# Layer 4's keys and values worked out inside layer 3, and its input statistics taken by halves

## The edit

- Layer 4's keys (`keys(3, 0)`) and value rows (`value_rows3`) are computed at tile 1 of layer 3's attention. Before, the keys were computed in the tail of that attention and the value rows in layer 3's router.
- GpSimd writes the eight value blocks into a buffer of eight (BL3) in place of one of two. Five are written in layer 3's attention, behind the normalisations of units 3 to 7, and three after `split_input2`.
- `project_values(3)` runs as units 0 to 2 ahead of the last batch of layer 3's `front`, and as units 3 to 7 between `front` and `router`. They take the place of 11 and 16 filling matmuls; six more in front of layer 4's attention go too.
- The stage of layer 4's input statistics has two parts of eight tiles. The first is worked out within the second round of layer 3's experts, whose loop on VectorE is written out. The second follows the experts, and its shifts come at tile 1 of layer 4's attention.
- Layer 4's attention on TensorE waits for the experts' last sum in X.

```diff
-PARTS = [[(0, TPB), (TPB, T)] if stage == 4 else [(0, T)] if stage % 2 == 0 else ...
+PARTS = [[(0, TPB), (TPB, T)] if stage == 4 else [(0, T // 2), (T // 2, T)] if stage == 6 else [(0, T)] if stage % 2 == 0 else ...
...
+        BL3 = under("BL3", 2 * (B * NK + 1), B * 2 * 8 * NK, F32)
...
@@ sync @@
                     sp.wait_ge(p_mm, PREP0[4])
+                    sp.wait_ge(gk_done, B)
...
@@ tensor @@
+            def value_rows3():
+
+                mm(PS[:, 4, 0:B * NK], AW[0:CD, P:2 * P], CT[:, :], start=True, stop=True).then_inc(p_mm, 1)
...
-            def project_values(l):
+            def project_values(l, first=0, units=None):
...
                 if l == 3:
-                    pe.wait_ge(e_mul, SLOT0[3])
+                    pe.wait_ge(upd_done, 3 * T)
...
-                for u in range(B * HALVES[l]):
+                for u in range(first, B * HALVES[l] if units is None else units):
...
                 if l == 3:
                     pe.wait_ge(gk_done, B)
+                    pe.wait_ge(e_mul, SLOT0[3])
+                    pe.wait_ge(e_acc, DOWN2 + B)
...
-                fill({2: 12, 3: 6}.get(l, 0), 7)
+                fill({2: 12}.get(l, 0), 7)
...
+                    if l == 2 and isinstance(t, int) and t == 1:
+                        keys(3, 0)
+                        value_rows3()
+                    if l == 2 and isinstance(t, int) and t == lag:
+                        pe.wait_ge(p_ev, values_made(3))
...
                 for b in range(B):
-                    if b == B - 1:
-                        fill({0: 6, 1: 7, 2: 11, 3: 3}[l], 2)
+                    if b == B - 1 and l == 2:
+                        project_values(3, 0, 3)
+                    elif b == B - 1:
+                        fill({0: 6, 1: 7, 3: 3}[l], 2)
...
                 if l == 2:
-                    fill(16, 2)
                     pe.wait_ge(r_count, 2)
...
-                    pe.wait_ge(p_ev, values_made(3))
+                    pe.wait_ge(p_ev, PREP0[4])
...
                 front(l)
-                if l < 3:
+                if l == 2:
+                    project_values(3, 3)
+                if l < 2:
                     prep(l + 1, lambda: router(l))
...
-                if l < 3:
+                if l < 2:
                     project_values(l + 1)
...
@@ gpsimd @@
+            def block3(u):
+
+                pool.wait_ge(p_mm, PREP0[3])
                 pool.wait_ge(p_ev, values_made(3))
...
+                w, b, hf = 8 * NK, u // 2, u % 2
+                g.tensor_tensor(BL3[:, u * w:(u + 1) * w].rearrange("p (h k) -> p h k", k=NK),
+                                KV[:, 1, b * NK:(b + 1) * NK].unsqueeze(1).to_broadcast([P, 8, NK]),
+                                headmask[:, 8 * hf:8 * hf + 8].unsqueeze(2).to_broadcast([P, 8, NK]), ALU.mult).then_inc(vb_ready, 1)
...
                         normalise(t, ph, hf)
+                        if l == 2 and isinstance(t, int) and 3 <= 2 * t + hf < 8:
+                            block3(2 * t + hf - 3)
...
                 if l == 2:
                     split_input2()
+                    for u in range(5, 2 * B):
+                        block3(u)
...
@@ vector @@
-                if l == 2:
-                    variances(4, 1)
+                if l >= 2:
+                    variances(2 * l, 1)
                     return
...
-                        if l == 2 and isinstance(t, int) and t == 1 and hf == 0:
-                            shifts(2, 1)
+                        if l >= 2 and isinstance(t, int) and t == 1 and hf == 0:
+                            shifts(l, 1)
...
-                with dve.Fori(0, B // 2) as r:
+                for r in range(B // 2):
                     for m in range(2 * N):
                         gated(2 * r, m)
                         if m == N:
                             outputs(2 * r, 0)
+                        if r and m == 1:
+                            variances(6, 0)
+                        if r and m == 3:
+                            shifts(3, 0)
                     outputs(2 * r, 1)
```

More of the change, by code:

```diff
@@ L80 @@
 TWICE = (3, 4, 7)
-PARTS = [[(0, TPB), (TPB, T)] if stage == 4 else [(0, T)] if stage % 2 == 0 else [(0, T - TPB), (T - TPB, T)] for stage in range(8)]
+PARTS = [[(0, TPB), (TPB, T)] if stage == 4 else [(0, T // 2), (T // 2, T)] if stage == 6 else [(0, T)] if stage % 2 == 0 else [(0, T - TPB), (T - TPB, T)] for stage in range(8)]
 PART0 = [sum(len(p) for p in PARTS[:stage]) for stage in range(8)]
@@ L115, in fused_decoder_kernel @@
         assert 3 * WCOLS[3] <= 8 * (B * NK + 1) + 8 * (2 * PADV + 2 * KMAX) and 3 * WCOLS[3] <= B * 16 * KMAX
+        BL3 = under("BL3", 2 * (B * NK + 1), B * 2 * 8 * NK, F32)
+        assert 2 * (B * NK + 1) + B * 2 * 8 * NK <= 8 * (B * NK + 1) + 8 * (2 * PADV + 2 * KMAX)
         KV = sb("KV", [P, 8, B * NK + 1])
@@ L266, in fused_decoder_kernel @@
         block = ctx.enter_context(nc.Block())
-        VB3 = VB[:, :, :].rearrange("p j n -> p (j n)")
         def gview(l):
@@ L343, in keys_between @@
         def keys_between(l, t, hf):
-            if l == 3:
+            if l >= 2:
                 return []
@@ L509, in keys @@
                         pe.wait_ge(aw_in[l], 16)
+                    if l in (1, 2):
                         pe.wait_ge(sub_ready, UNIT0[l] - 1)
@@ L513, in keys @@
                     pe.wait_ge(mask_made, 1)
-                mm(PS[:, j % 2, 0:B * NK], AW[0:CD, j * P:(j + 1) * P], (CTM if l == 2 else CT)[:, :], start=True, stop=True).then_inc(p_mm, 1)
+                mm(PS[:, 6 if l == 3 else j % 2, 0:B * NK], AW[0:CD, j * P:(j + 1) * P], (CTM if l == 2 else CT)[:, :], start=True, stop=True).then_inc(p_mm, 1)
             def prep(l, between):
@@ L554, in prep @@
                        start=True, stop=True).then_inc(p_mm, 1)
-                if l == 3:
-                    between()
-            def project_values(l):
+            def value_rows3():
+                mm(PS[:, 4, 0:B * NK], AW[0:CD, P:2 * P], CT[:, :], start=True, stop=True).then_inc(p_mm, 1)
+            def project_values(l, first=0, units=None):
                 n0 = values_made(l)
@@ L585, in project_values @@
                             for n, (j, col) in enumerate(ws):
-                                lhs = VB[:, j, col:col + m] if l < 3 else VB3[:, col:col + m]
+                                lhs = VB[:, j, col:col + m] if l < 3 else BL3[:, u * 8 * NK + P * c:u * 8 * NK + P * c + m]
                                 op = mm(acc, lhs, AW[:, w0 + j * P:w0 + (j + 1) * P], start=(n == 0), stop=(n == len(ws) - 1 and not bias))
@@ L1032, in keys, with value_rows3 @@
                 act.wait_ge(p_mm, PREP0[l] + j + 1)
-                take(l, KV[:, j, 0:B * NK], PS[:, j % 2, 0:B * NK], bk).then_inc(p_ev, 1)
+                take(l, KV[:, j, 0:B * NK], PS[:, 6 if l == 3 else j % 2, 0:B * NK], bk).then_inc(p_ev, 1)
+            def value_rows3():
+                act.wait_ge(p_mm, values_made(3))
+                take(3, KV[:, 1, 0:B * NK], PS[:, 4, 0:B * NK], bv).then_inc(p_ev, 1)
             def prep(l):
@@ L1079, in first_blocks, with project_values @@
                     blocks(l, 0, hf)
-            def project_values(l):
+            def project_values(l, first=0, units=None):
                 n0, H = values_made(l), HALVES[l]
-                for u in range(B * H):
+                for u in range(first, B * H if units is None else units):
                     b, hf, bank_ = u // H, u % H, value_bank(u)
@@ L1157, in body @@
                             q_out(t + 1, nxt)
+                        if l == 2 and hf == 0 and isinstance(t, int) and t == 1:
+                            keys(3, 0)
+                            value_rows3()
+                        if l == 3 and hf == 0 and isinstance(t, int) and t == 3:
+                            act.wait_ge(shift_ready, shifts_before(l) + 2)
                         if hf:
@@ L1177, in front @@
                 for b in range(B):
+                    if l == 2 and b == B - 1:
+                        project_values(3, 0, 3)
                     act.wait_ge(f_xt, B * l + b + 1)
@@ L1362, in prep @@
                                         BM4[:, :].unsqueeze(2).to_broadcast([P, 4, NK]), ALU.mult).then_inc(gk_done, 1)
-            def blocks3():
+            def block3(u):
+                pool.wait_ge(p_mm, PREP0[3])
                 pool.wait_ge(p_ev, values_made(3))
[L1367 to L1374, removed]
+                w, b, hf = 8 * NK, u // 2, u % 2
+                g.tensor_tensor(BL3[:, u * w:(u + 1) * w].rearrange("p (h k) -> p h k", k=NK),
+                                KV[:, 1, b * NK:(b + 1) * NK].unsqueeze(1).to_broadcast([P, 8, NK]),
+                                headmask[:, 8 * hf:8 * hf + 8].unsqueeze(2).to_broadcast([P, 8, NK]), ALU.mult).then_inc(vb_ready, 1)
             def attention(l):
@@ L1537, in _ @@
                 powers(2 * l, 0)
-                if l == 2:
-                    powers(4, 1)
```

(5 more changed lines are left out.)

## The program it belongs to

```python
x = x + _L2_xattn_ref(_layernorm(x, axis=-1), ctx_768, L2_xattn_g_norm, ...)
x = x + _L2_ffn_ref(_layernorm(x, axis=-1), L2_ffn_gate_w, ...)
x = x + _L3_xattn_ref(_layernorm(x, axis=-1), ctx_768, L3_xattn_wq, ...)
x = x + _L3_ffn_ref(_layernorm(x, axis=-1), L3_ffn_ln_gamma, ...)

def _L3_xattn_ref(x, y, wq, bq, wk, bk, wv, bv, wo, bo):
    N_HEADS = 16; HEAD_DIM = 8
    ...
    q = x @ wq.T + bq
    k = y @ wk.T + bk          # y is the context: it does not depend on x
    v = y @ wv.T + bv
    ...
    score = jnp.einsum('bhqd,bhkd->bhqk', q, k) * scale
    attn = jax.nn.softmax(score, axis=-1)
    out = jnp.einsum('bhqk,bhkd->bhqd', attn, v)
    out = out.transpose(0, 2, 1, 3).reshape(B, SQ, E)
    return out @ wo.T + bo
```

## Baseline

| what | value |
| --- | --- |
| time, median of 3 runs | 959.66 us (956.81 to 962.23) |
| the profiled execution's own time | 970.19 us |
| its span | 968.4 us |
| busy PE / DVE / ACT / POOL | 858.0 / 574.6 / 448.4 / 392.6 us |
| chain that ended last | PE 58%, issue 12%, DVE 12%, POOL 8%, ACT 6%, DMA 3% |
| mean granted TensorE clock | 0.939 |

### Profiler output for the unedited kernel

How to read it: one execution, slowest core, us unless ns; L and a number is a source line. 1 busy time by engine, 2 the same in 40 slices (tenths; PEclk the granted TensorE clock), 3 DMA queues, 4 the chain that set the end, 5 groups by cost and what they waited for, 6 DMA issues and landing times.

```text
span 968.4 us, 17100 instructions
## 1 busy us (share of the span) xinstructions
PE 858.0 (89%) x5373; PEld 680.6 (70%) x5373; DVE 574.6 (59%) x1437; ACT 448.4 (46%) x1094; POOL 392.6 (41%) x412
## 2 busy tenths in 40 slices
PE   8899999999979986899969997899899984799990
PEld 5778886999867762456838776577667763499990
DVE  2298884555408948232189998434389887455544
ACT  5655555666535521523536664332456641144430
POOL 1444443111013443736635556320444440567751
PEclk9999999999989976699999999899999997799996
DMA  9700000000021000124240000000200005221115
GB/s 314 254 7 0 0 1 1 2 0 0 1 93 70 1 1 20 46 72 144 67 151 2 0 0 1 1 1 0 98 1 1 1 7 136 31 35 30 44 37 142
DMA packets 32506, 43.87 MB, mean 45 GB/s; under 512 B 3858, under 2 KB 24628, under 8 KB 31938
## 3 DMA queue, kind: packets, MB, share of 16 engines
q1 hardware_dynamic: 27842, 35.12, 11.4%
q0 software_dynamic: 4608, 8.02, 3.4%
HBM read 29.34 MB, written 15.25 MB: 46 GB/s over the span
## 4 chain that ended last, share of the span: by engine, by line
PE 58%; issue 12%; DVE 12%; POOL 8%; ACT 6%; DMA 3%; POOLq 0%; DVEq 0%; SPq 0%; ACTq 0%
PE PS L667 8%; PE PS L960 5%; PE PS L636 4%; PE PS L587 4%; PE PS L814 3%; POOL slots L1504 3%; PE PS L645 3%; POOL PR L1388 2%; PE PS L501 2%; PE PS L895 2%; PE PS L943 2%; PE PS L944 2%; PE PS L945 2%; PE PS L793 2%; PE PS L792 2%
## 5 line engine op out<-in xcount | busy, mean ns | idle before, releaser
L1388 POOL TENSOR_TENSOR PR<-PR,RI 128x616 f32<-128x616 f32 (+1 forms) x112 | 137.0, 1223 | 206.5 <-DVE RI L1670 206.5
L667 PE MATMUL PS<-VW,PT 128*128 128x128 f32 (+5 forms) x1120 | 153.5, 285 | 16.9 <-ACT PT L1116 8.1
L667 PEld LDWEIGHTS PS<-VW,PT 128*128 128x128 f32 (+2 forms) x1120 | 135.8, 194 | 38.1 <-issue 12.2
L1116 ACT ACTIVATE PT<-PS 128x512 f32<-128x512 f32 x112 | 66.8, 596 | 126.5 <-PE PS L650 126.5
L1642 DVE TENSOR_REDUCE MX<-PS 128x8 f32<-128x616 f32 (+1 forms) x112 | 88.8, 793 | 55.3 <-PE PS L636 45.9
L636 PE MATMUL PS<-G,XTB 128*128 (+3 forms) x320 | 100.7, 438 | 2.7 <-DVE PR L1653 2.7
L1130 ACT ACTIVATE PR<-PR 128x616 f32<-128x616 f32 (+1 forms) x112 | 81.1, 724 | 31.4 <-DVE PR L1653 24.8
L1659 DVE TENSOR_REDUCE RS<-PR 128x8 f32<-128x616 f32 (+1 forms) x112 | 88.7, 792 | 10.1 <-ACT PR L1130 6.3
L2026 DVE TENSOR_TENSOR HS<-PS,GS 128x384 f32<-128x384 f32 (+2 forms) x80 | 42.4, 530 | 86.1 <-ACT GS L1269 86.0
L636 PEld LDWEIGHTS PS<-G,XTB 128*128 128x128 f32 x320 | 55.8, 194 | 44.1 <-issue 42.8
L501 PE MATMUL PS<-FILL 128*128 128x512 bf16 x231 | 67.4, 440 | 9.2 <-DVE X L2048 4.9
(11 more groups left out here) (263 smaller groups left out, 1846.3 us busy)
## 6 DMA issues: line engine op xcount, KB each, us to landing
made<-XS SPq DMA_DIRECT2D x2, 2048.0 KB, 20.2
AW<-in_aw SPq DMA_DIRECT2D x2, 2048.0 KB, 7.8
RW<-made SPq DMA_DIRECT2D x16, 256.0 KB, 5.0
WS<-in_ew SPq DMA_DIRECT2D x8, 384.0 KB, 3.2
WK<-in_ew SPq DMA_DIRECT2D x3, 768.0 KB, 5.7
WG<-in_ew SPq DMA_DIRECT2D x3, 768.0 KB, 9.7
slots<-XS SPq DMA_DIRECT2D x1, 2064.0 KB, 13.0
XS<-slots SPq DMA_DIRECT2D x8, 258.0 KB, 3.1
```

The costliest lines, as they stand in the source:

```text
L667: op = mm(acc, PT[0:m, c, :], VW[0:m, batch_of(t), hf * 5 + c, :], start=(hf == 0 and c == 0), stop=end)
L1116: A(PT[:, 0:4, :], PS[:, 4, :].rearrange("p (c n) -> p c n", n=P), ACT.Copy).then_inc(pte_ready, 1)
L1388: g.tensor_tensor(p, p, RI[:, q, :].unsqueeze(2).to_broadcast([P, 8, KEYS[l]]), ALU.mult).then_inc(prob_ready, 1)
```

## On the chip

Faster: a run takes 0.65% less time than it did.

| what | before | after |
| --- | --- | --- |
| median | 960.58 us (20 runs) | 954.47 us (20 runs) |
| ratio to before | | 0.9935, 95% interval 0.9913 to 0.9957 |
| the profiled execution's time and span | 970.19 and 968.4 us | 952.0 and 950.2 us |
| its mean granted clock | 0.939 | 0.950 |

The kernel is 6.1 us faster. The two spans differ by 18.2 us, but they can't be read as the gain. The profiled execution of before was 9.6 us above its median, and 6.75 us of the difference lie ahead of everything that the diff touches: layer 3's attention began at 496.10 us before and at 489.35 us after.

What follows compares the result with a forecast made beforehand. The prediction took program order between layer 3's experts and layer 4's attention as the bound. Its terms, -14.5 + 1 + 2 + 1 + 0.5 = -10 us, gave 949.7 us, in a range of 945.5 to 955.5.

Steps and rivals of the forecast that it cites:

- The gap would go: Between layer 3's experts and layer 4's attention only the wait for X stays, removing up to 14.55 us.
- Three projection units would delay the last transposes: In layer 3's front, three units of about 3.8 us replace filling matmuls and delay the last transposes about 1 us.
- five would fit in the router's gap: Five projection units, about 6.3 us, just about fit TensorE's gap from about 617 to 624.82 us in layer 3's router.
- The value blocks on GpSimd would hold VectorE's router chain: Three blocks beside VectorE's chain in layer 3's router cost 1 to 3 us, entered in the total as 2 us.
- The path by which all eight blocks would hold VectorE: Rival: blocks hold VectorE 9.6 us, projection delays router 6.3 us, time near 961 us; no separate chance given.
- 1 us was set down for the attention of layer 3: In layer 3's attention, five value blocks on GpSimd and the key and value products cost 1 us.
- 0.5 us for the statistics inside the experts: In layer 3's experts, the first half's statistics mostly fit behind TensorE and cost about 0.5 us.
- the sum: Whole kernel: gain of 14.5 us less costs of 1, 2, 1 and 0.5 us, about -10 us, so 949.7 us.

## Review

### Why the prediction came near, and where its sum was off

The main cause of the measured outcome is the removed gap between layer 3's experts and layer 4's attention. From the experts' last sum in X to the first transpose it took 14.55 us in both traces of the kernel before and 0.36 us in both of the changed kernel. Against it the traces show 3.3 us more in layer 3's front and router, and 1.1 us more where layer 4's attention starts, at a low clock of TensorE. From layer 3's attention on they give 9.2 us in the mean of two traces of each kernel (11.4 and 6.9 us by pair). The medians give 6.1 us of 960.58 (ratio 0.9935, 0.9913 to 0.9957); a lower mean clock covers a part of what lies between, by an estimate, and the rest is open.

- **The gap would go, worth up to 14.55 us: right, 14.2 us.** Three things stood side by side in it: the projection on TensorE, its results on ScalarE, and VectorE's statistics with GpSimd's power. That the gap closes only with both halves of the change is shown: with the statistics put back in one piece it was 6.62 us and the kernel took 961.58 us, as long as before; with the statistics by halves and nothing else it was 14.67 us and the kernel took 960.78 us.
- **Three projection units would delay the last transposes by about 1 us, and five would fit in the router's gap: right.** The front took 8.2 us instead of 7.0, in both traces. The five units ended at 618.08 us, and the count matmuls, which started at 620.85, waited for VectorE.
- **The value blocks on GpSimd would hold VectorE's router chain by 1 to 3 us: right, 1.7 us.** The stretch from the router's first sum to its count matmuls grew by 2.1 us, from 7.53 to 9.61. With the three blocks moved into the attention it fell to 7.92 us, so the blocks are 1.7 us of this. The operations held were those with two inputs in SBUF: 1.09 and 1.20 us beside a block, 0.29 us without. A reduction beside a block kept its 0.28 us. The Trainium skill, "SBUF — State Buffer", section "Who interferes with whom", states that an instruction of VectorE with two SBUF inputs contends with one of GpSimd that reads SBUF, and calls the pair of ports that they share an exclusive lock. The trace agrees in these rows. The path by which all eight blocks would hold VectorE for their whole 1.2 us each did not come: in layer 3's attention VectorE was busy for 100.3 and 101.4 us, where it was busy for 100.6 and 101.2 before.
- **1 us was set down for the attention of layer 3, with five blocks and two more products beside it, and 0.5 us for the statistics inside the experts: neither can be told from nothing.** The attention took 113.7 and 114.7 us, where it took 114.2 and 113.0 before; the experts took 55.4 and 56.8 us, where they took 57.2 and 56.6. Two traces of one kernel differ by up to 1.4 us in these stages.
- **The step that was off is the sum: it put the gain at 10 us, and had no term for TensorE's clock.** It gave 949.7 us with a range of 945.5 to 955.5; the median came to 954.47 us, 6.1 us less than before and inside the range near its upper end. One part has a place: where layer 4's attention starts, the clock was at the lower of its two levels (0.50, or 1.2 GHz, from 678 to 684 us) behind a stretch in which TensorE was busy 1.95 of 4 us, and the start took 4.7 and 5.0 us instead of 3.7 and 3.8. The Trainium skill, "TensorE: Matmul & The Clock Gate", section "What's actually happening", says that "the default state is throttled, and activity releases the throttle". The trace agrees here: with filling matmuls at this start the clock stayed at 1.00 and the start took 3.8 us. That the fills did it is not shown, as in the trace with the three blocks moved the same start ran at 1.00 without them and took 3.6 us.
- **The other part is shown only as a mean.** Runs of the changed kernel had a mean granted clock of 0.9436 and 0.9447, where runs of the kernel before had 0.9465 and 0.9462. Straight lines through time and clock put the two kernels 8.7 and 8.0 us apart at a clock of 0.945, which is near the traces' mean of 9.2. The lines of the kernel before have slopes of 733 and 701 us for 1.0 of clock, so the lower clock is worth about 2.1 us (0.0029 x 733) in one comparison and 1.1 us (0.0015 x 701) in the other, an estimate from these runs. It counts in part what stands under the start above: 6 us at 0.50 lower the mean of a 950 us run by 0.003 (0.5 x 6 / 950), as much as the larger of these two differences. In which stages the clock is lower from run to run stays open. Filling the start of layer 4's attention did not bring it back: so filled, the kernel took 956.5 us at a mean clock of 0.9417. One more place is layer 3's front, where the projection units now stand: in two of five traces with the projection there (with the start filled, and with the three blocks moved) it ran at 0.83 and took 9.8 and 10.0 us, in the others it ran at 1.00 and took 8.2 us, and in all three traces without the projection there it ran at 1.00. The mean clock was also lower (0.940) in the two variants with the projection moved and either the statistics whole or the last blocks earlier, and 0.946 where the projection stayed in its old place.

### What to carry to other kernels

A gap in which two chains run side by side closes only when both are moved: here each alone gave no gain in the measured times, and both together 6 us. Moved work costs where it lands, so read the new place for what already runs there, above all for VectorE operations with two SBUF inputs beside GpSimd. Where the traces' stages and the medians differ by some microseconds, put time against the granted clock of each run before looking for another wait, and take a second trace of each kernel: the two pairs here gave 11.4 and 6.9 us.

### What the runs showed of the hardware that had not been expected

One program's time follows its mean granted clock closely from run to run: 35 runs of the kernel before lie between 956.43 us at 0.954 and 968.06 us at 0.942, about 730 us for 1.0 of clock. Two kernels whose medians differ by 6 us can so show spans 18 us apart in single traces.
